# Four rearrangements around a decision-tree FFN and the attention behind it, in an eight-layer transformer kernel

## The chip, the cores and the metric

The kernel runs on one Trainium2 chip, on all 8 of its cores at once. Each core has five engines with instruction queues of their own: PE (matmuls; it writes its results to PSUM), DVE (the vector engine), ACT (the scalar engine, activation functions), POOL (GpSimd) and SP (which only issues transfers here). An engine takes its instructions strictly in the order in which the kernel issues them; between engines there are semaphores. The metric is the device time of the slowest core in microseconds (us), the median of several runs.

## The reference, cut to what is computed

The stream x has 32 sequences of 128 tokens with 128 features. Each of four layers adds an attention over a second sequence of 77 tokens and then an FFN:

```python
x = x + _L0_xattn_ref(_layernorm(x), ctx, ...)   # 16 heads of 8 features
x = x + _L0_ffn_ref(_layernorm(x), W_in, b_in, W_out)   # 8 decision trees of depth 7
x = x + _L1_xattn_ref(_layernorm(x), ctx, ctx, mask, ...)   # 16 heads, scores clipped to +-100, masked
x = x + _L1_ffn_ref(_layernorm(x), ...)   # 16 experts, 4 of them for each token
x = x + _L2_xattn_ref(_layernorm(x), ctx, Wq, Wk, Wv, ..., slot_norm_w, input_norm_w)   # slots, 3 rounds
x = x + _L2_ffn_ref(...)
x = x + _L3_xattn_ref(...)
x = x + _L3_ffn_ref(...)
```

Three of these parts are touched. The tree FFN:

```python
logits = x @ W_in.T + b_in            # 8 trees x 255 nodes
decisions = (logits > 0)
acts = silu(logits)
# dmap: 1 on the nodes of the path that the decisions take from the root, else 0
out = (acts * dmap).reshape(B, WIDTH) @ W_out.T
```

The second attention:

```python
scores = einsum('bhqd,bhkd->bhqk', q, k) * scale
scores = clip(scores, -100.0, 100.0)
scores = where(mask == 0, -inf, scores)
out = einsum('bhqk,bhkd->bhqd', softmax(scores), v)
```

And of the slot attention (the fifth part) only its preparation: `rmsnorm(P, input_norm_w) @ Wk.T`, the same with Wv, and `rmsnorm(slots, slot_norm_w) @ Wq.T`. The kernel folds the norm weights into Wq, Wk and Wv ahead of time, since they are factors of the features.

## The kernel before, in words

Each core takes 4 sequences; there is no traffic between cores. The 4 sequences are two pairs (g = 0 and 1, 256 tokens each), so that one pair can be normalised while the other is multiplied. All weights come in by 16 transfers that SP issues at the start. The whole program is a list of phases (`build`); each engine gets the instructions of all phases one after the other, and the order within a phase is written out by hand in the methods `tensor`, `scalar`, `vector`, `gpsimd`. There is no scheduler.

The names, in the order of the program:

- **Attention with heads** (`HeadsAttention`, run twice: x0 and x1; x1 has `clipped` and `follows` set). Its work is cut into 8 units i = 0 to 7: sequence i // 2, and half i % 2 of the 16 heads. For each unit PE makes the scores (L643: two matmuls, one for each quad of four heads, so half 0 uses quads 0 and 1, half 1 quads 2 and 3). DVE takes the scores out of PSUM, in x1 with clip and mask (L665, twice), and finds the maxima (L670); the maxima are subtracted, in x1 by DVE for units 0 and 7 (L674) and by GpSimd for units 1 to 6 (L686); ACT takes exponentials (L844); PE turns them (L766, "turn_powers", two steps of three transposes for a unit), ACT copies those (L852), PE multiplies by the values (L780, "sum_values"). After two units ACT copies a sequence's sums (L860) and DVE divides by the sum of the exponentials (`divide`, L900 and L903).
- **Head queries**: `project_q` (L629) is one matmul for each pair. `take_q_by_act` and `take_q_by_vector` copy its four quads (32 rows each) to `head_qT`, with the bias: ACT quads 0 and 1 (L718), DVE quads 2 and 3 (L728), and each counts one semaphore up when both of its quads are done. `scores` waits for both semaphores.
- **Asides**: between its own units, an attention issues steps that later phases need. x1's aside prepares the slot attention: after unit 3's softmax DVE folds the slot weights (L1625, three 128x128 products; L1628, L1630, L1633 for biases) and forms the unit-length context (L1636, "the unit operation").
- **Tree FFN** (`TreeFFN`): 16 steps, one for each tree and pair. A step s has two logit matmuls (L1009), DVE's decision (L1114), two count matmuls that find the path (L1019, "count(s)"), ACT's SiLU (L1080), DVE's two masks (L1125) and two matmuls with the output weights that accumulate over all trees (L1028, "product(s)"). PE runs product(s - 1) behind count(s). Behind the last step ACT copies the output (`take_out`), PE turns it back (L294) and DVE adds it to x with the statistics for the next layer norm (`add`: L301, L243, L248, L252). GpSimd takes the reciprocal root of the variance (L258, `power`) and DVE normalises (L266, xn). PE turns xn (L275), ACT copies it, and so the next layer begins.
- The first two units of x1 start inside the tree phase: scores(0) is issued ahead of product(14), and scores(1) ahead of the turning back; DVE's softmax(0) stands ahead of the addition.

## Time and profile before

| what | us |
|---|---|
| median of 3 runs (217.83, 218.85, 218.85) | 218.85 |
| the profiled execution, its own time | 217.56 |
| its span, on the slowest core (core 5; the page rounds to 215.6) | 215.7 |
| its span on core 0 | 214.2 |
| PE busy, share of the span | 198.8 (92%) |
| DVE busy | 147.3 (68%) |
| ACT busy | 110.6 (51%) |
| POOL busy | 46.9 (22%) |

PE is the engine with the most work, and the chain of work that ended last runs over PE for 63% of the span and over DVE for 21%. A busy PE in this table is a modelled end, so short waits between two matmuls are read from the timeline rather than from the share. Times in the timeline count from the start of the span. In brackets at a row's end stands the idle time of that engine just ahead of it, and what ended it.

### The profile page before, as it was taken

The page shows a single profiled execution, that of the slowest core. Times are in us where ns is not written, and L with a number is a line of the kernel's source. Part 1 is how long each engine was busy: PE and PEld are TensorE (multiplying, and loading weights), DVE is VectorE, ACT ScalarE, POOL GpSimd, SP SyncE. Part 2 cuts the span into 40 slices and gives each one's busy share as a digit, 9 for nine tenths or more (in the row PEclk, how much of TensorE's full clock was granted, in tenths as well). Part 3 has the DMA queues.
Part 4 walks back from the last instruction along what each step waited for, and adds up shares of the span by engine and source line. Part 5 has one row for each costly group of instructions (what it writes and reads, how often), then busy time and mean ns, then how long its engine had stood idle before and what let it go on. Part 6 is the DMA issues. An engine that isn't in the chain of part 4 may idle for free.

```text
span 215.6 us, 3654 instructions; the slowest of 8 cores (213.6 to 215.7 us)
## 1 busy us (share of the span) xinstructions
PE 198.8 (92%) x1205; PEld 157.3 (73%) x1205; DVE 147.3 (68%) x520; ACT 110.6 (51%) x291; POOL 46.9 (22%) x84
## 2 busy tenths in 40 slices
PE   8859999899999898999997999999999998999993
PEld 5538988778887676788985666787877785557773
DVE  5498488287778778795768866466667768587743
ACT  2546666654435743554757761465566660181332
POOL 5292401010001024534101001120302113372020
PEclk9999999999999998899999999999999999999999
DMA  5999600000000000000000000000000000000001
GB/s 105 287 298 335 223 3 0 3 0 0 3 0 2 0 0 3 2 0 2 3 0 2 3 0 0 0 0 3 0 2 2 3 0 0 0 2 3 0 0 49
DMA packets 3066, 7.19 MB, mean 33 GB/s; under 512 B 283, under 2 KB 2075, under 8 KB 2664
## 3 DMA queue, kind: packets, MB, share of 16 engines
q1 hardware_dynamic: 3048, 6.97, 10.7%
q8 instruction: 9, 0.15, 0.3%
q14 instruction: 9, 0.07, 0.1%
HBM read 6.71 MB, written 0.26 MB: 32 GB/s over the span
## 4 chain that ended last, share of the span: by engine, by line
PE 63%; DVE 21%; ACT 7%; issue 5%; POOL 3%; POOLq 0%; DVEq 0%; ACTq 0%
PE bank L780 7%; PE bank L643 6%; PE bank L1028 5%; PE bank L1009 5%; PE bank L229 5%; PE bank L766 4%; PE bank L1384 4%; ACT slots_powers L1855 2%; PE bank L1354 2%; PE bank L2103 2%; PE bank L275 2%; DVE xn L266 2%; PE bank L1718 2%; DVE ln_stats L243 1%; POOL ln_rstd L258 1%
## 5 line engine op out<-in xcount | busy, mean ns | idle before, releaser
L258 POOL TENSOR_TENSOR ln_rstd<-ln_shifted_var,minus_half 128x2 f32<-128x2 f32 x16 | 11.2, 702 | 89.1 <-DVE ln_shifted_var L252 87.6
L229 PE MATMUL bank<-idle 128*128 128x256 bf16 x187 | 26.1, 291 | 1.0 <-POOL rms_eps L373 1.0
L780 PEld LDWEIGHTS bank<-x_v,head_powersT 128*128 128x128 f32 x192 | 24.1, 192 | 1.0 <-issue 0.3
L780 PE MATMUL bank<-x_v,head_powersT 128*128 128x36 f32 x192 | 24.7, 270 | 0.0
L229 PEld LDWEIGHTS bank<-idle 128*128 128x128 bf16 x187 | 19.4, 105 | 5.2 <-POOL rms_eps L373 1.0
L852 ACT COPY head_powersT<-bank 128x384 f32<-128x384 f32 x32 | 15.1, 479 | 15.5 <-PE bank L766 15.2
L643 PE MATMUL bank<-x_own_kT,head_qT 128*128 128x308 f32 x64 | 20.5, 445 | 1.6 <-DVE head_qT L728 1.4
L1080 ACT ACTIVATE wide<-bank,w_tree_in 128x256 f32<-128x256 f32 (+1 forms) x32 | 13.6, 471 | 14.6 <-DVE tree_decide L1114 14.6
L766 PE MATMUL bank<-w_first,head_powers 128*128 128x128 f32 x96 | 16.5, 288 | 2.5 <-ACT head_powers L844 1.8
L1009 PE MATMUL bank<-xnT,w_tree_in 128*128 128x256 f32 (+1 forms) x64 | 17.3, 385 | 0.3 <-ACT wide L1080 0.2
L766 PEld LDWEIGHTS bank<-w_first,head_powers 128*128 128x128 f32 x96 | 12.2, 154 | 5.9 <-ACT head_powers L844 2.5
L1028 PE MATMUL bank<-wide,w_tree_out 128*128 128x256 f32 (+1 forms) x64 | 16.3, 379 | 0.0
L1125 DVE SCALAR_TENSOR_TENSOR wide<-bank,w_tree_in,wide 128x256 f32<-128x256 f32 (+1 forms) x32 | 14.0, 479 | 1.4 <-PE bank L1019 0.8
L643 PEld LDWEIGHTS bank<-x_own_kT,head_qT 128*128 128x128 f32 x64 | 11.5, 199 | 4.6 <-issue 2.1
L266 DVE TENSOR_SCALAR xn<-x_stream,ln_mean_var,ln_rstd 128x128 f32<-128x128 f32 x32 | 11.3, 394 | 4.2 <-POOL ln_rstd L258 4.2
L1009 PEld LDWEIGHTS bank<-xnT,w_tree_in 128*128 128x128 f32 (+1 forms) x64 | 11.4, 189 | 2.8 <-ACT wide L1080 1.5
L844 ACT ACTIVATE head_powers<-head_below 128x616 f32<-128x616 f32 x16 | 11.6, 726 | 2.9 <-POOL head_below L686 2.3
L1028 PEld LDWEIGHTS bank<-wide,w_tree_out 128*128 128x128 f32 (+1 forms) x64 | 11.0, 190 | 1.1
L1114 DVE TENSOR_SCALAR tree_decide<-bank,w_tree_in 128x256 bf16<-128x256 f32 x16 | 7.7, 482 | 5.8 <-PE bank L1009 5.8
L275 PE MATMUL bank<-w_first,xn 128*128 128x128 f32 x32 | 6.7, 292 | 4.4 <-DVE xn L266 4.3
L665 DVE SCALAR_TENSOR_TENSOR head_below<-bank,x_limit 128x308 f32<-128x308 f32 x16 | 6.9, 470 | 5.0 <-PE bank L643 4.9
L1384 PE MATMUL bank<-wide,w_moe 128*128 128x256 f32 x36 | 9.8, 394 | 0.3 <-DVE wide L1510 0.3
(263 smaller groups left out, 408.7 us busy)
## 6 DMA issues: line engine op xcount, KB each, us to landing
w_moe<-in_moe SPq DMA_DIRECT2D x1, 1184.0 KB, 17.0
w_tree_in<-in_tree_in SPq DMA_DIRECT2D x1, 1029.0 KB, 9.9
w_tree_out<-in_tree_out SPq DMA_DIRECT2D x1, 1024.0 KB, 13.8
w_gated<-in_gated SPq DMA_DIRECT2D x1, 584.0 KB, 17.7
w_slots<-in_slots SPq DMA_DIRECT2D x1, 580.0 KB, 14.6
w_masks<-in_masks SPq DMA_DIRECT2D x1, 335.8 KB, 11.0
w_x<-in_x SPq DMA_DIRECT2D x1, 323.5 KB, 6.7
x_stream<-in_x SPq DMA_DIRECT2D x2, 128.0 KB, 4.0
```

The source lines that it names most:

```text
L229: self.nc.tensor.matmul(self.bank[:, bank, cols(0)], self.idle[:, :], self.idle[:, 0:1].broadcast_to([128, PAIR * TOK]), start=True, stop= ...
L258: self.nc.gpsimd.tensor_tensor(out=self.rstd[:, seqs(g)], in0=self.shifted[:, seqs(g)], in1=self.minus_half[:, seqs(g)], op=ALU.pow).then_ ...
L266: last = self.nc.vector.tensor_scalar(self.xn[:, j, :], self.x[:, j, :], self.mean_var[:, j, 0:1], self.rstd[:, j:j + 1], ALU.subtract, AL ...
L643: last = chip.nc.tensor.matmul(chip.bank[:, self.SCORES + quad, 0:QUAD * KEYS], buf.qT[:, quad, seq(j)], self.context.own_kT[:, j, :, :] . ...
L766: last = nc.tensor.transpose(bank[:, self.TURNED + g, c * TOK:(c + 1) * TOK], padded[:, at:at + 128], chip.ident[:, :])
L780: last = nc.tensor.matmul(bank[:, self.SUMS, self.WIDTH * part:self.WIDTH * (part + 1)], buf.powersT[:, part, c * TOK:(c + 1) * TOK], self ...
L852: nc.scalar.copy(buf.powersT[:, q % QUADS, :], bank[:, self.TURNED + g, 0:self.CHUNKS * TOK])\
L1009: nc.tensor.matmul(bank[0:m, self.IN + k % self.IN_BANKS, cols(0)], w_in[:, at:at + m], chip.xnT[:, cols(g)], start=True, stop=True)\
L1028: nc.tensor.matmul(bank[:, self.OUT[g], cols(0)], w_out[0:m, t, c, :], self.masked[0:m, k % self.BUFFERS, cols(g)], start=(k % self.PER == ...
L1080: nc.scalar.activation(self.act_of[0:m, k % self.BUFFERS, cols(g)], bank[0:m, self.IN + k % self.IN_BANKS, cols(0)], ACT.Silu, bias=b_in[0 ...
L1125: nc.vector.scalar_tensor_tensor(out=self.masked[0:m, k % self.BUFFERS, cols(g)], in0=bank[0:m, self.COUNT + c, cols(0)], scalar=target[0: ...
L1384: nc.tensor.matmul(bank[:, self.OUT[g], cols(0)], w["w_down"][:, k, :], self.units[:, k, cols(g)], start=(n == 0), stop=(n == self.C - 1))\
```

## The change

Five edits, all of them in order or in place; the arithmetic is the same.

1. In the tree's last step PE issues product(14) ahead of scores(0), not behind it.
2. The head queries are counted quad by quad. ACT takes quads 0 and 2, DVE quads 1 and 3, each quad counts, and scores for half 0 wait for the first of each engine only.
3. In the second attention DVE itself subtracts the maxima of unit 1, as it did for units 0 and 7; GpSimd starts with unit 2.
4. The folding of the slot weights goes from DVE, in the middle of the second attention, to GpSimd, at the end of the first one (`fold`). The unit operation stays on DVE and goes one step back, behind softmax(4).
5. The last division of the first attention goes behind the tree's first decision on DVE.

```diff
     def scores(self, pe, i):
-        pe.wait_ge(buf.q_by_act, nth(self.run, j // PAIR))
-        pe.wait_ge(buf.q_by_vector, nth(self.run, j // PAIR))
+        pe.wait_ge(buf.q_by_act, 2 * nth(self.run, j // PAIR) - 1 + half)
+        pe.wait_ge(buf.q_by_vector, 2 * nth(self.run, j // PAIR) - 1 + half)
...
-            if i in (0, self.UNITS - 1):
+            if i in (0, 1, self.UNITS - 1):
...
     def take_q_by_act(self, act, g):
-        for quad in range(QUADS // 2):
+        for quad in (0, 2):
...
     def take_q_by_vector(self, dve, g):
-        for quad in range(QUADS // 2, QUADS):
+        for quad in (1, 3):
...
     def vector(self, dve):
-            if i % 2 and not (i == 7 and self.after):
+            if i in (1, 3, 5):
                 self.divide(dve, i // 2)
     def gpsimd(self, pool):
-            for i in range(1, self.UNITS - 1):
+            for i in range(2, self.UNITS - 1):
                 self.subtract(pool, i)
...
+        if not self.follows:
+            self.moe.after.context.fold(pool)
         for g in PAIRS:
             self.chip.power(pool, self.p + 1, g)
...
             count(step)
+            if step:
+                product(step - 1)
             if step == self.CHUNKS // 2 - 1:
                 pe.wait_ge(self.act_ready, self.CHUNKS)
                 self.after.scores(pe, 0)
-            if step:
-                product(step - 1)
...
         decisions(0)
+        self.before.divide(dve, SEQS - 1)
...
+    def fold(self, pool):
+        nc, w = self.chip.nc, self.w
+        w.wait(pool)
+        for name, factor in (("w_q", "slot_norm"), ("w_k", "input_norm"), ("w_v", "input_norm")):
+            last = nc.gpsimd.tensor_scalar(w[name], w[name], w[factor], None, ALU.mult)
+        last.then_inc(self.folded, 1)
...
     def aside(self, engine, what, i):
-            if i == 1:
-                w.wait(dve)
-                for name, factor in (("w_q", "slot_norm"), ("w_k", "input_norm"),
-                                     ("w_v", "input_norm")):
-                    last = nc.vector.tensor_scalar(w[name], w[name], w[factor], None, ALU.mult)
...
+        if what == "vector" and i == 2:
+            engine.wait_ge(self.rms_ready, 2)
+            nc.vector.tensor_tensor(out=self.unit[:, :, :], in0=chip.ctx[:, :, :],
```

PE at the end of the tree, before: count(15) in two rows, scores(0), product(14) and product(15) in one row, scores(1), the turning back, and unit 0's first transposes.

```order
L1019 MATMUL bank<-tree_decide,w_masks 128x256
L1019 MATMUL bank<-tree_decide,w_masks 127x256
L643 MATMUL bank<-x_own_kT,head_qT 128x308 x2
L1028 MATMUL bank<-wide,w_tree_out 128x256 x4
L643 MATMUL bank<-x_own_kT,head_qT 128x308 x2
L294 MATMUL bank<-w_first,outT 128x128 x2
L766 MATMUL bank<-w_first,head_powers 128x128 x3
```

The same place now (line numbers behind L1009 are two higher in the changed file).

```order
L1021 MATMUL bank<-tree_decide,w_masks 128x256
L1021 MATMUL bank<-tree_decide,w_masks 127x256
L1030 MATMUL bank<-wide,w_tree_out 128x256 x2
L643 MATMUL bank<-x_own_kT,head_qT 128x308 x2
L1030 MATMUL bank<-wide,w_tree_out 128x256 x2
L643 MATMUL bank<-x_own_kT,head_qT 128x308 x2
L294 MATMUL bank<-w_first,outT 128x128 x2
L766 MATMUL bank<-w_first,head_powers 128x128 x3
```

product(14) has moved ahead of scores(0), so that the wait for the head queries stands behind it; product(15) still stands behind scores(0).

DVE in the second attention, before: softmax(3), pair 1's head queries, the folding with its bias operations, the unit operation, the division of the first sequence, softmax(4).

```order
L670 TENSOR_REDUCE head_largest<-head_below 128x8
L728 TENSOR_SCALAR head_qT<-bank,w_x 32x256 x2
L1625 TENSOR_SCALAR w_slots<-w_slots 128x128 x3
L1628 TENSOR_TENSOR slots_half_b<-w_slots 128x2
L1630 TENSOR_SCALAR slots_half_b<-w_slots 128x1
L1633 TENSOR_SCALAR slots_half_b<-slots_half_b 128x2
L1636 TENSOR_TENSOR slots_ctx_unit<-ctx,slots_ctx_rms 77x512
L900 RECIPROCAL head_inverse<-head_raw 128x16
L903 TENSOR_TENSOR head_out<-head_raw,head_inverse 128x128
L665 SCALAR_TENSOR_TENSOR head_below<-bank,x_limit 128x308 x2
L670 TENSOR_REDUCE head_largest<-head_below 128x8
```

The same stretch of DVE now.

```order
L670 TENSOR_REDUCE head_largest<-head_below 128x8
L728 TENSOR_SCALAR head_qT<-bank,w_x 32x256 x2
L900 RECIPROCAL head_inverse<-head_raw 128x16
L903 TENSOR_TENSOR head_out<-head_raw,head_inverse 128x128
L665 SCALAR_TENSOR_TENSOR head_below<-bank,x_limit 128x308 x2
L670 TENSOR_REDUCE head_largest<-head_below 128x8
L1638 TENSOR_TENSOR slots_ctx_unit<-ctx,slots_ctx_rms 77x512
```

Six instructions are gone between the head queries and the division, and the unit operation stands behind the maxima of unit 4.

GpSimd from the end of the first attention on: the bias additions, the four head-key products for the second attention, and the reciprocal roots for the tree; the rows with + are new.

```order
 L744 TENSOR_TENSOR x_stream<-x_stream,x_bias 128x256 x2
 L459 TENSOR_TENSOR x_own_kT<-x_kT,w_x 128x308 x4
+L1623 TENSOR_SCALAR w_slots<-w_slots 128x128 x3
+L1626 TENSOR_TENSOR slots_half_b<-w_slots 128x2
+L1628 TENSOR_SCALAR slots_half_b<-w_slots 128x1
+L1631 TENSOR_SCALAR slots_half_b<-slots_half_b 128x2
 L258 TENSOR_TENSOR ln_rstd<-ln_shifted_var,minus_half 128x2 x3
```

The folding stands ahead of the tree's reciprocal roots in GpSimd's queue, and it waits there for the transfer of the slot weights.

## Rows read from the trace of the kernel before

**Rows 1.** Spans of the cores: us from first to last instruction, mean granted clock.

```profile
core 0: 214.2 us, clock 1.000
core 5: 215.7 us, clock 0.992
```

**Rows 2.** Stretches, core 5: length, busy PE, PEld, DVE, ACT, POOL, clock, DMA, GB/s.

```profile
84.00:88.00 4.00, 3.76 (x13) 2.71 (x13) 1.84 (x5) 1.29 (x3) 1.22 (x1) 0.58 0.01 4
```

**Rows 3.** Timeline, PE of core 0: start, length, line, operation, shape, count, [idle before].

```profile
73.62 0.48 PE L1019 MATMUL bank<-tree_decide,w_masks 127*128 127x256 bf16 x2
75.00 1.27 PE L643 MATMUL bank<-x_own_kT,head_qT 128*128 128x308 f32 x4 [0.90 <-DVE head_qT L728]
76.11 1.90 PE L1028 MATMUL bank<-wide,w_tree_out 128*128 128x256 f32 x8
77.84 1.20 PE L643 MATMUL bank<-x_own_kT,head_qT 128*128 128x308 f32 x4
...
79.69 0.52 PE L766 MATMUL bank<-w_first,head_powers 128*128 128x128 f32 x3 [0.43 <-issue]
...
83.80 0.44 PE L275 MATMUL bank<-w_first,xn 128*128 128x128 f32 x2 [0.79 <-DVE xn L266]
84.47 0.55 PE L766 MATMUL bank<-w_first,head_powers 128*128 128x128 f32 x3 [0.23 <-ACT head_powers L844]
...
88.91 1.28 PE L643 MATMUL bank<-x_own_kT,head_qT 128*128 128x308 f32 x4 [0.47 <-ACT head_qT L718]
...
95.78 0.55 PE L766 MATMUL bank<-w_first,head_powers 128*128 128x128 f32 x3 [0.61 <-ACT head_powers L844]
```

**Rows 4.** The page's 40 slices of 5.4 us: tenths busy, of PE and DMA.

```profile
PE   8859999899999898999997999999999998999993
...
DMA  5999600000000000000000000000000000000001
```

**Rows 5.** Timeline, DVE of core 0.

```profile
73.75 0.99 DVE L728 TENSOR_SCALAR head_qT<-bank,w_x 32x256 f32<-32x256 f32 x2
74.77 0.88 DVE L1125 SCALAR_TENSOR_TENSOR wide<-bank,w_tree_in,wide 128x256 f32<-128x256 f32 x2
76.31 0.86 DVE L665 SCALAR_TENSOR_TENSOR head_below<-bank,x_limit 128x308 f32<-128x308 f32 x2 [0.66 <-PE bank L643]
...
78.04 0.80 DVE L674 TENSOR_TENSOR head_below<-head_below,head_largest 128x616 f32<-128x616 f32 x1
79.30 0.42 DVE L301 TENSOR_TENSOR x_stream<-bank,x_stream 128x256 f32<-128x256 f32 x1 [0.46 <-PE bank L294]
...
82.25 1.49 DVE L266 TENSOR_SCALAR xn<-x_stream,ln_mean_var,ln_rstd 128x128 f32<-128x128 f32 x2
...
88.84 1.69 DVE L1625 TENSOR_SCALAR w_slots<-w_slots 128x128 f32<-128x128 f32 x3
...
91.98 0.86 DVE L665 SCALAR_TENSOR_TENSOR head_below<-bank,x_limit 128x308 f32<-128x308 f32 x2
```

**Rows 6.** Timeline, GpSimd of core 0.

```profile
82.41 1.25 POOL L686 TENSOR_TENSOR head_below<-head_below,head_largest 128x616 f32<-128x616 f32 x1 [0.90 <-DVE head_largest L670]
```

**Rows 7.** Timeline, core 0, DVE in the expert stage.

```profile
113.90 0.60 DVE L266 TENSOR_SCALAR xn<-x_stream,ln_mean_var,ln_rstd 128x128 f32<-128x128 f32 x2
```

**Rows 8.** Timeline, ACT of core 0.

```profile
87.52 0.94 ACT L718 ACTIVATE head_qT<-bank,w_x 32x256 f32<-32x256 f32 x2
```

**Rows 9.** GpSimd by line: shape, count | busy, mean ns | idle before, releaser.

```profile
L2593 POOL TENSOR_SCALAR wide<-w_mix 128x128 f32<-128x128 f32 x2 | 1.3, 660 | 0.1
```

**Rows 10.** Timeline, GpSimd of core 5 at the tree's first reciprocal root.

```profile
37.24 0.71 POOL L258 TENSOR_TENSOR ln_rstd<-ln_shifted_var,minus_half 128x2 f32<-128x2 f32 x1 [11.32 <-DVE ln_shifted_var L252]
```

**Rows 11.** Timeline, core 0, logit matmuls at the tree's start.

```profile
42.49 1.32 PE L1009 MATMUL bank<-xnT,w_tree_in 128*128 128x256 f32 x4
...
44.35 1.03 PE L1009 MATMUL bank<-xnT,w_tree_in 128*128 128x256 f32 x4
```

**Rows 12.** Timeline, PE of core 5 in the first attention, ahead of unit 1.

```profile
12.44 0.44 PE L275 MATMUL bank<-w_first,xn 128*128 128x128 f32 x2 [1.72 <-DVE xn L266]
```

More of the change, by code:

```diff
@@ L715, in take_q_by_act @@
         act.wait_ge(buf.q_made, nth(self.run, g))
-        for quad in range(QUADS // 2):
+        for quad in (0, 2):
             rows = slice(32 * quad, 32 * quad + 32)
-            last = chip.nc.scalar.activation(buf.qT[rows, quad, cols(g)],
+            chip.nc.scalar.activation(buf.qT[rows, quad, cols(g)],
                                              chip.bank[rows, self.turn_bank(g), cols(0)],
-                                             ACT.Identity, bias=self.w["b_q"][rows, :])
-        last.then_inc(buf.q_by_act, 1)
+                                             ACT.Identity, bias=self.w["b_q"][rows, :])\
+                .then_inc(buf.q_by_act, 1)
     def take_q_by_vector(self, dve, g):
@@ L725, in take_q_by_vector @@
         dve.wait_ge(buf.q_made, nth(self.run, g))
-        for quad in range(QUADS // 2, QUADS):
+        for quad in (1, 3):
             rows = slice(32 * quad, 32 * quad + 32)
-            last = chip.nc.vector.tensor_scalar(buf.qT[rows, quad, cols(g)],
+            chip.nc.vector.tensor_scalar(buf.qT[rows, quad, cols(g)],
                                                 chip.bank[rows, self.turn_bank(g), cols(0)],
-                                                self.w["b_q"][rows, :], None, ALU.add)
-        last.then_inc(buf.q_by_vector, 1)
+                                                self.w["b_q"][rows, :], None, ALU.add)\
+                .then_inc(buf.q_by_vector, 1)
     def take_heads(self, act, g):
@@ L812, in tensor @@
                 else:
-                    pe.wait_ge(buf.q_by_act, nth(self.run, PAIRS[-1]))
-                    pe.wait_ge(buf.q_by_vector, nth(self.run, PAIRS[-1]))
+                    pe.wait_ge(buf.q_by_act, 2 * nth(self.run, PAIRS[-1]))
+                    pe.wait_ge(buf.q_by_vector, 2 * nth(self.run, PAIRS[-1]))
             self.aside.aside(pe, "tensor", i)
@@ L1614, in take_v @@
             .then_inc(self.v_ready, 1)
-    def aside(self, engine, what, i):
-        chip, nc, w = self.chip, self.chip.nc, self.w
-        if what == "vector":
-            dve = engine
-            if i == 1:
-                w.wait(dve)
-                for name, factor in (("w_q", "slot_norm"), ("w_k", "input_norm"),
-                                     ("w_v", "input_norm")):
-                    last = nc.vector.tensor_scalar(w[name], w[name], w[factor], None, ALU.mult)
-                last.then_inc(self.folded, 1)
-                nc.vector.tensor_tensor(out=self.half_b[:, 0:2], in0=w["b_ih"][:, 0:2],
-                                        in1=w["b_hh"][:, 0:2], op=ALU.add)
-                nc.vector.tensor_scalar(self.half_b[:, 2:3], w["b_hh"][:, 2:3], 0.5, None,
-                                        ALU.mult).then_inc(self.folded, 1)
-                dve.wait_ge(self.folded, 2)
-                nc.vector.tensor_scalar(self.half_b[:, 0:2], self.half_b[:, 0:2], 0.5, None,
-                                        ALU.mult).then_inc(self.folded, 1)
-                dve.wait_ge(self.rms_ready, 2)
-                nc.vector.tensor_tensor(out=self.unit[:, :, :], in0=chip.ctx[:, :, :],
-                                        in1=bc(self.rms[:, :], 2, DIM),
-                                        op=ALU.mult).then_inc(self.unit_ready, 1)
@@ new lines, in fold @@
+    def fold(self, pool):
[4 more added lines that the diff above has]
+        last.then_inc(self.folded, 1)
+        nc.gpsimd.tensor_tensor(out=self.half_b[:, 0:2], in0=w["b_ih"][:, 0:2],
+                                in1=w["b_hh"][:, 0:2], op=ALU.add)
+        nc.gpsimd.tensor_scalar(self.half_b[:, 2:3], w["b_hh"][:, 2:3], 0.5, None, ALU.mult)\
+            .then_inc(self.folded, 1)
+        pool.wait_ge(self.folded, 2)
+        nc.gpsimd.tensor_scalar(self.half_b[:, 0:2], self.half_b[:, 0:2], 0.5, None, ALU.mult)\
+            .then_inc(self.folded, 1)
@@ L1640, in aside_gpsimd @@
+    def aside(self, engine, what, i):
+        chip, nc = self.chip, self.chip.nc
+        if what == "vector" and i == 2:
+            engine.wait_ge(self.rms_ready, 2)
+            nc.vector.tensor_tensor(out=self.unit[:, :, :], in0=chip.ctx[:, :, :],
+                                    in1=bc(self.rms[:, :], 2, DIM),
+                                    op=ALU.mult).then_inc(self.unit_ready, 1)
     def aside_gpsimd(self, pool):
```

## The prediction

> **What bounds the kernel now.** I read the spans of the cores first. Core 5 ends last, with the mean granted clock 0.992 where core 0 has 1.000 [rows 1]. The view by stretches says where: on core 5 the clock is 0.58 between 84 and 88 us, a mixture of full speed (2.4 GHz) and half (1.2 GHz) [rows 2]. That is all of it: 0.42 of 4 us are 1.7, and 0.008 of 215.7 us are 1.7 as well. So core 5's last place is worth 215.7 - 214.2 = 1.5 us, and the work itself is best read on core 0, which kept full speed. Then the timeline of PE on core 0 [rows 3]: from the tree FFN's last step to the middle of the second attention PE stands idle for 0.90, 0.43, 0.79, 0.23, 0.47 and 0.61 us, 3.4 us in all, by the modelled ends of its matmuls. The row of the page in 40 slices has PE at 8 or 9 tenths almost everywhere else, up to the expert stage (its 22nd slice, from 113 us) and beyond [rows 4], so a gap that is closed here moves everything behind it; nothing later waits for a clock of its own. What ends each gap stands in its row: DVE (head queries), DVE (xn), ACT (the exponentials, which in turn wait for the row maximum and GpSimd's subtraction), ACT (head queries), ACT again. The DVE timeline over the same stretch [rows 5] shows the engine nearly full, and that is where the change works.
>
> **Term 1: tree end up to unit 1.** Before, PE finishes count(15) (it starts at 73.62), then scores(0) stands in its queue until 75.00, because it waits for both head-query operations of DVE (73.75 to 74.74), and product(14) and product(15) are queued behind it [rows 3, 5]. Now product(14) comes ahead. Its masks are done by then. One product takes (77.84 - 76.11) / 2 = 0.87 us of PE's queue. It can start between 73.85 and 74.10 (the modelled end of the count; PE's rows overlap each other by up to 0.26, and I take 73.85). So it ends at 74.72, and scores(0), which now needs only the first of DVE's two operations (done at 73.75 + 0.50 = 74.25) starts at once: 0.28 earlier (0.03 with the other start). The larger part is what follows: product(15) can start at about 75.8, when its masks (74.77 + 0.88 = 75.65) are just done, scores(1) at 76.7 in place of 77.84, and the transposes that turn the output back end 1.1 us earlier.
>
> Which wait ends last after that? DVE's softmax(0) needs scores(0): about 76.0 in place of 76.31, through at 78.5 (it took 76.31 to 78.84). The addition that stood at 79.30 after 0.46 of waiting for PE now waits for nothing: 78.55, a gain of 0.75, and so does softmax(1) behind it, whose maximum, on which GpSimd started at 82.41, is known at 81.6. Here the subtraction of unit 1 moves from GpSimd to DVE. On GpSimd it ran from 82.41 to 83.66 [rows 6]; on DVE it costs 0.80 (the row at 78.04), 81.6 to 82.4. The exponentials of unit 1 start 1.25 earlier. What is queued behind it on DVE is the normalising of xn. It pays the 0.80, but it took 1.49 beside GpSimd's subtraction (82.25 to 83.74) against 0.60 for the same two instructions with GpSimd at rest [rows 5, 7]; so it now runs 82.4 to 83.0, 0.7 earlier. PE's transposes of xn start at 83.1 in place of 83.80, and the transposes of unit 1's powers at 83.35 in place of 84.47. **Term 1 is 1.1 us**; if xn stays stretched by the same 0.89 it is 0.25.
>
> One gap grows: PE has nothing between the turning back (ending at about 77.9) and unit 0's exponentials (about 79.4), some 1.4 us where there were 0.43 at that place. This is counted above, since the times of PE's steps are followed through.
>
> **Term 2: scores(4).** It waited 0.47 for ACT's two head-query operations, 87.52 to 88.46 [rows 3, 8]. Now the first of each engine is enough, 0.47 earlier. The steps from unit 1's transposes to scores(4) took 88.91 - 84.47 = 4.44; without the wait they are 3.9. **Term 2 is 0.5**, between 0.2 (then unit 2's exponentials, which still wait for GpSimd, are late) and 0.6.
>
> **Term 3: the folding of the slot weights.** On DVE the three weight products take 1.69 from 88.84 and the small bias operations follow, some 2.0 us ahead of the division and of softmax(4) at 91.98 [rows 5]. softmax(4) is late by that, and GpSimd's subtraction, ACT's exponentials and the 0.61 of PE's idle time at 95.78 hang on it [rows 3]. With the folding gone, softmax(4) waits for scores(4) and the division only, about 88.9, three us earlier, and PE's own queue is the later one at unit 4 (95.78 - 1.1 - 0.5 - 0.7 = 93.5). The gap of 0.61, by the starts nearer 0.77, closes. **Term 3 is 0.7**, between 0 and 0.8.
>
> Where the folding goes: GpSimd gets it behind the last head-key product of the first attention and ahead of the tree's first reciprocal root. Three products at 0.66 (the same operation and shape in the last stage [rows 9]) and three small operations, at most as long, are 2.0 to 4.0 us; I take 2.5. GpSimd waits there for 11.32 us before 37.24 [rows 10], so they fit. It also waits for the slot weights' transfer: the DMA row of the page is at zero from the sixth slice of 5.4 us on [rows 4], so the weights are there by 27 us. Cost nothing, with 7 to 9 us of cover; without that cover the tree's first normalising would wait, one us for each us. The unit operation moves one step back on DVE, where softmax(5) waits for PE anyway: nothing, or the contention of the rival below.
>
> **Term 4: the tree's start.** The first decision goes ahead of the last division of the first attention. ACT's first SiLU waits for that decision and PE's logits(3) for the SiLU: four logit matmuls took 1.32 there where four take 1.03 two microseconds later [rows 11]. The decision can run while DVE waits for ACT's sums. Of the 0.29 I take 0.2, since the division itself may come 0.1 later: **0.2**, between -0.1 and 0.3.
>
> **First attention.** Head queries quad by quad let its scores(0) start a little earlier, but unit 0's softmax comes behind xn on DVE, and PE's next step waits 1.72 for that same xn [rows 12]: nothing.
>
> **Sum.** 1.1 + 0.5 + 0.7 + 0.2 = 2.5 us (1.2%); the low ends together give 0.35, the high ends (1.1, 0.6, 0.8, 0.3) 2.8. A full-speed core goes from 214.2 to 211.7. The profiled execution took 217.56 with a span of 215.7, so 1.9 lie around the span; less 2.5 it would be 215.1, with core 5's low stretch kept. The median shown is 218.85, 1.3 above the profiled execution; less 2.5 it is 216.4. I take the mean of the four times shown, 218.3, and get **215.8**.
>
> **Rivals.** A: the low clock goes. It came on core 5 behind PE's gaps of 0.43, 0.79 and 0.23; with 0.6 and next to none at that place no core may fall there: 211.7 + 1.9 = 213.6. For it: those gaps close. Against it: 1.4 us of idle time now lie in one piece near 78.
>
> B: DVE and GpSimd still hold each other up. By the rows, xn lost 0.89 beside a subtraction on GpSimd [rows 5 to 7]. The unit operation now follows softmax(4)'s maximum on DVE, in the moment in which GpSimd begins unit 4's subtraction, and the division of unit 1 falls beside GpSimd's bias additions. If 0.89 are lost once on the way to unit 4's exponentials, term 3 is gone, and with 0.3 of term 2 the gain is 1.5: 216.8. The Trainium skill's page "SBUF — State Buffer" (section "SBUF: two separate sides") says that VectorE and GpSimd share a port pair, that an operation of VectorE with two SBUF inputs or in a two-port mode and one of GpSimd lock each other out for a whole instruction, and that the first to start has it. By that rule the loser waits out the other's whole instruction here; xn's row, which ends as GpSimd's subtraction ends, agrees.
>
> C: unit 0 is what holds. If product(14) starts late and xn stays stretched, term 1 is 0.25, and if PE then waits for the same exponentials as before, terms 2 and 3 give 0.4 more: with term 4 some 0.8, 217.5; less, if GpSimd's folding ran past 37 us, which that cover speaks against.
>
> D, the slower side: the clock. The new gap of 1.4 us stands just ahead of PE's densest run. Each low stretch costs the slowest core up to the 1.5 measured on core 5. Two more of them in one core (one behind the gap near 78, one further on) cost 3.0, more than the 2.5 gained; from two on it decides, three make 218.3 - 2.5 + 4.5 = 220.3. Against it: the slowest core had one such stretch before [rows 1, 2], and the sum of the gaps falls.
>
> **Chances and range.** Forecast 0.50, A 0.18, B 0.15, C 0.11, D 0.06. About 0.5% (1.1 us) is what a measurement of this kernel can tell from no change. Forecast and A are faster by more, B in two cases of three, so 0.78; C and the rest of B are within, 0.16; D is slower, 0.06. The range goes from A with the high ends of the sum (211.4 + 1.9 = 213.3) to the low ends (218.3 - 0.35, 217.9); D and the tails are left out.
>
> **What would show it.** In the trace after: product(14) between count(15) and scores(0) with no gap (term 1); the addition of the tree's output right behind softmax(0) on DVE, and xn in 0.6 rather than 1.49; scores(4) 3.9 behind unit 1's transposes (term 2); no wait ahead of unit 4's transposes (term 3); GpSimd's folding over by about 29 us; four logits in about 1.0 at 42.5 (term 4). On a full-speed core unit 4's transposes start near 93.3 (term 4 included) and the span is near 211.7. I am wrong if PE still waits near 0.6 there, if DVE's addition waits for PE, or if the low stretches multiply.

## The result and the profile after

The changed kernel takes 214.97 us (median of 4 runs, 214.54 to 215.05) against 218.38 for the kernel before beside it (4 runs, 217.83 to 218.85): 0.985 of the time, interval 0.982 to 0.987. Run a second time, together with the experiments (label again below), it took 214.49 (214.23 to 214.91, ratio 0.982, 0.979 to 0.985). The forecast of 215.8 is 0.8 to 1.3 us above that; 214.97 lies inside its range. Executions in the slow state are left out of every median, ratio and count: one of the kernel before (238.11), one each of fold_on_vector (239.38) and scores_first (240.47), in which the cores of one die took up to 13% longer at a lower clock, and one of fold_only (220.38).

Spans and clocks of the changed kernel, a full-speed core and the two slowest, against [rows 1]:

```profile
core 2: 212.1 us, clock 0.992
core 3: 210.8 us, clock 1.000
core 5: 212.2 us, clock 0.990
```

Timeline of PE on core 3, from the tree's last count to unit 4's transposes (against [rows 3]; its rows there are core 0's, and both cores had full speed):

```profile
72.80 0.48 PE L1021 MATMUL bank<-tree_decide,w_masks 127*128 127x256 bf16 x2
73.11 1.03 PE L1030 MATMUL bank<-wide,w_tree_out 128*128 128x256 f32 x4
73.98 1.20 PE L643 MATMUL bank<-x_own_kT,head_qT 128*128 128x308 f32 x4
75.02 1.03 PE L1030 MATMUL bank<-wide,w_tree_out 128*128 128x256 f32 x4
75.89 1.20 PE L643 MATMUL bank<-x_own_kT,head_qT 128*128 128x308 f32 x4
76.92 0.38 PE L294 MATMUL bank<-w_first,outT 128*128 128x128 f32 x2
78.60 0.52 PE L766 MATMUL bank<-w_first,head_powers 128*128 128x128 f32 x3 [1.30 <-issue]
...
82.09 0.44 PE L275 MATMUL bank<-w_first,xn 128*128 128x128 f32 x2 [0.18 <-DVE xn L266]
82.36 0.52 PE L766 MATMUL bank<-w_first,head_powers 128*128 128x128 f32 x3
...
86.26 1.28 PE L643 MATMUL bank<-x_own_kT,head_qT 128*128 128x308 f32 x4
...
92.36 0.53 PE L766 MATMUL bank<-w_first,head_powers 128*128 128x128 f32 x3
```

product(14) stands right behind the count, scores(0) has no wait, and of six gaps two are left: 1.30 where 0.43 were, and 0.18 where 0.79 were. The timeline of DVE on the same core, against [rows 5]:

```profile
73.96 0.88 DVE L1127 SCALAR_TENSOR_TENSOR wide<-bank,w_tree_in,wide 128x256 f32<-128x256 f32 x2
75.22 0.86 DVE L665 SCALAR_TENSOR_TENSOR head_below<-bank,x_limit 128x308 f32<-128x308 f32 x2 [0.38 <-PE bank L643]
...
77.66 0.41 DVE L301 TENSOR_TENSOR x_stream<-bank,x_stream 128x256 f32<-128x256 f32 x1
...
80.72 0.80 DVE L674 TENSOR_TENSOR head_below<-head_below,head_largest 128x616 f32<-128x616 f32 x1
81.44 0.60 DVE L266 TENSOR_SCALAR xn<-x_stream,ln_mean_var,ln_rstd 128x128 f32<-128x128 f32 x2
...
87.15 0.63 DVE L903 TENSOR_TENSOR head_out<-head_raw,head_inverse 128x128 f32<-128x128 f32 x1
...
89.43 0.68 DVE L1638 TENSOR_TENSOR slots_ctx_unit<-ctx,slots_ctx_rms 77x512 f32<-77x512 f32 x1
```

The addition (L301) waits for nothing, unit 1's subtraction (80.72) is DVE's own, xn takes 0.60. The timeline of GpSimd on core 3, with the folding that it now does and what stands behind it (against [rows 10]):

```profile
25.09 1.77 POOL L1623 TENSOR_SCALAR w_slots<-w_slots 128x128 f32<-128x128 f32 x3
...
27.30 0.23 POOL L1631 TENSOR_SCALAR slots_half_b<-slots_half_b 128x2 f32<-128x2 f32 x1
36.43 0.72 POOL L258 TENSOR_TENSOR ln_rstd<-ln_shifted_var,minus_half 128x2 f32<-128x2 f32 x1 [8.89 <-DVE ln_shifted_var L252]
```

To compare kernels I take intervals between PE rows of one core, since cores come to the same row at times up to 0.9 us apart (in the changed kernel xn's first transposes ahead of unit 1 of the first attention start at 11.62 us of the span on core 3 and at 12.45 on core 5). On cores at full speed in a stretch these intervals agree to about 0.02 us. Edit 5 acts in the first of them, edits 1 to 3 in the second, edit 2 once more in the third, edit 4 in the fourth:

| interval, us | before | after |
|---|---|---|
| first tree logits to count(15) | 33.13 | 32.98 |
| count(15) to unit 1's transposes | 10.85 | 9.57 |
| unit 1's transposes to scores(4) | 4.44 | 3.90 |
| scores(4) to unit 4's transposes | 6.87 | 6.09 |

That is 0.15 + 1.28 + 0.54 + 0.78 = 2.75 us. From unit 4's transposes to the end nothing changed (210.8 - 92.36 = 118.4 after, 214.2 - 95.78 = 118.4 before).

The rest is the clock. Below, a full-speed core is one with a mean granted clock of 0.996 or more, and low clock is a stretch in which the granted clock is below 1. In the 50 executions of the kernel before whose cores are listed, full-speed cores end at 214.0 in the mean and the slowest core at 215.9; 148 of 400 cores end at 215.2 or later, at least one in 47 of the 50. In 8 executions of the changed kernel full-speed cores end at 211.1, the slowest at 212.4. So the slowest core gained 3.5, some 0.7 more than the intervals. The low clock of [rows 2] at 84 to 88 us is gone from the profiled execution. Another has become more frequent, in the first attention. The view by stretches of core 5 (columns as in [rows 2]: the clock is the third number from the end):

```profile
8.00:12.00 4.00, 2.33 (x13) 1.58 (x12) 2.85 (x11) 2.09 (x7) 2.42 (x4) 1.00 0.93 289
12.00:16.00 4.00, 3.55 (x11) 2.58 (x12) 2.75 (x5) 2.45 (x7) 3.54 (x11) 0.62 0.99 332
84.00:88.00 4.00, 4.00 (x29) 3.38 (x28) 3.54 (x7) 2.86 (x7) 2.12 (x2) 1.00 0.00 0
```

Between 12 and 16 us the clock is 0.62, behind a wait of 2.12 us for xn; between 84 and 88 it is 1.00 and PE is busy throughout. The first attention has slack there (on core 3, at full speed, PE waits 0.95 for ACT three matmul groups further on), so the low clock costs 0.53 us of the way to the first logits (28.72 in place of 28.19), where the one at 84 to 88 cost 1.36 (5.80 in place of 4.44 from unit 1's transposes to scores(4)).

### The profile page after: what moved, and what is told of

It reads as the page before. It is cut to its first block, busy times and chain, and to the rows that moved or that the text cites. A ratio compares the mean times of both kernels' runs of the same rounds, so it can differ in the third digit from the quotient of the medians.

```text
span 212.1 us, 3655 instructions; the slowest of 8 cores (210.8 to 212.2 us)
## 1 busy us (share of the span) xinstructions
PE 197.7 (93%) x1205; PEld 157.2 (74%) x1205; DVE 145.4 (69%) x515; ACT 110.7 (52%) x291; POOL 48.5 (23%) x89
## 4 chain that ended last, share of the span: by engine, by line
PE 69%; DVE 20%; issue 4%; ACT 4%; POOL 1%; POOLq 0%; DVEq 0%
PE bank L780 9%; PE bank L643 7%; PE bank L1011 5%; PE bank L1030 5%; PE bank L766 5%; PE bank L229 5%; PE bank L1387 4%; ACT slots_powers L1857 2%; PE bank L275 2%; PE bank L1357 2%; DVE xn L266 2%; PE bank L2105 2%; PE bank L1720 2%; PE bank L1021 1%; DVE ln_stats L243 1%
## 5 line engine op out<-in xcount | busy, mean ns | idle before, releaser
L766 PE MATMUL bank<-w_first,head_powers 128*128 128x128 f32 x96 | 16.0, 281 | 1.6 <-issue 1.3
L266 DVE TENSOR_SCALAR xn<-x_stream,ln_mean_var,ln_rstd 128x128 f32<-128x128 f32 x32 | 10.4, 366 | 4.2 <-POOL ln_rstd L258 4.2
L1357 PE MATMUL bank<-xnT,w_moe 128*128 128x256 f32 x36 | 9.9, 392 | 0.0
```

The lines of the kernel that those rows point to most:

```text
L266: last = self.nc.vector.tensor_scalar(self.xn[:, j, :], self.x[:, j, :], self.mean_var[:, j, 0:1], self.rstd[:, j:j + 1], ALU.subtract, AL ...
L766: last = nc.tensor.transpose(bank[:, self.TURNED + g, c * TOK:(c + 1) * TOK], padded[:, at:at + 128], chip.ident[:, :])
L1357: nc.tensor.matmul(bank[:, self.up_bank(m), cols(0)], w["w_up"][:, self.order[n], :], chip.xnT[:, cols(g)], start=True, stop=True).then_in ...
```

## The experiments

My theory was: the four terms add, and the 0.7 beyond them is low clock that PE's gaps set off. The rivals: one edit carries the gain and the others stand in for it; the low clock comes and goes by itself. The second run of the changed kernel comes first.

> The changed kernel once more, beside the others. If its gain is the 2.75 us that the starts on two full-speed cores show (count(15) to unit 4's transposes 22.16 before, 19.56 now, and 0.15 in the tree's start) plus the low-clock stretch near 84 us that is gone, it is again near 215.0 and no core has a low stretch between 75 and 95 us. If the missing stretch was chance, one or two of the eight cores show it again between 75 and 95 us and the time is near 216.

The time is 214.49, half a microsecond below the 215.0 expected; the intervals are the same to 0.02; low clock at 11 to 18 us on five cores, on none at 75 to 95. Confirmed.

**One edit undone at a time.** Edit 4, the folding back on DVE:

```diff
-        if not self.follows:
-            self.moe.after.context.fold(pool)
...
+        if what == "vector" and i == 1:
+            self.fold(engine)
```

> Only the folding goes back to DVE, ahead of the first division, with the unit operation left behind softmax(4). Theory (the folding is term 3): softmax(4) moves from 87.8 to about 89.7, and on a full-speed core scores(4) to unit 4's transposes goes from 6.10 to 7.0, the time from 215.0 to about 215.9. Rival (PE's own queue hides it now that softmax(4) has the head queries early): the interval stays within 6.1 to 6.3 and the time at 215.0.

218.38 us (median of nine, 216.79 to 219.82; ratio 1.001, 0.998 to 1.004): the whole gain is gone. The interval grew from 6.09 to 7.16 (7.0 was expected), and the others stayed. But low clock came with it, here in the timeline of PE on core 5 behind the new gap:

```profile
92.30 1.59 PE L780 MATMUL bank<-x_v,head_powersT 128*128 128x36 f32 x12
94.80 0.86 PE L766 MATMUL bank<-w_first,head_powers 128*128 128x128 f32 x3 [0.90 <-ACT head_powers L844]
95.45 2.26 PE L643 MATMUL bank<-x_own_kT,head_qT 128*128 128x308 f32 x4
```

Four score matmuls take 2.26 where they take 1.20 at full speed. In the nine executions full-speed cores end at 212.25, 1.1 more than after, which is the interval. But 22 of 72 cores have a mean clock under 0.987 and end at 215.5 in the mean. My expectation of 215.9 missed 2.5 us, and it is on these low-clock cores that the time is lost.

Edit 3, unit 1's subtraction back on GpSimd:

```diff
-            if i in (0, 1, self.UNITS - 1):
+            if i in (0, self.UNITS - 1):
...
-            for i in range(2, self.UNITS - 1):
+            for i in range(1, self.UNITS - 1):
                 self.subtract(pool, i)
```

> Only the subtraction of unit 1 goes back to GpSimd. Theory: xn on DVE is stretched again from 0.60 to about 1.5 and unit 1's exponentials start 0.45 later; count(15) to unit 1's transposes goes from 9.56 to 10.0, the time to about 215.4. Rival (DVE pays for the subtraction as much as it saves, 0.80 against 0.89): the interval stays at 9.5 to 9.6 and the time at 215.0.

215.53 (ratio 0.987, 0.984 to 0.990); count to unit 1's transposes 10.03. Confirmed, with the cause in two rows of its timeline on core 3, DVE's and then GpSimd's:

```profile
81.35 1.49 DVE L266 TENSOR_SCALAR xn<-x_stream,ln_mean_var,ln_rstd 128x128 f32<-128x128 f32 x2
```

```profile
81.52 1.25 POOL L686 TENSOR_TENSOR head_below<-head_below,head_largest 128x616 f32<-128x616 f32 x1 [0.90 <-DVE head_largest L670]
```

Beside GpSimd's subtraction xn takes 1.49 again and ends as the subtraction ends. Of the time, some 0.2 more come from a pause of DVE far behind, which fold_only below has too.

Edits 1 and 2 in the second attention, together and one by one:

```diff
-            if step:
-                product(step - 1)
             if step == self.CHUNKS // 2 - 1:
                 pe.wait_ge(self.act_ready, self.CHUNKS)
                 self.after.scores(pe, 0)
+            if step:
+                product(step - 1)
...
-        pe.wait_ge(buf.q_by_act, 2 * nth(self.run, j // PAIR) - 1 + half)
+        pe.wait_ge(buf.q_by_act, 2 * nth(self.run, j // PAIR) - 1 + (half if self.run == 0 else 1))
```

(the second also for q_by_vector).

> Two edits undone together in the second attention: product(14) behind scores(0), and scores waits for both quads of each engine. Theory (term 1 hangs on what stands between count(15) and scores(0)): PE stands 0.9 idle behind count(15) again, scores(1) and the turning back come 1.1 later, count(15) to unit 1's transposes goes from 9.56 to about 10.2 (DVE's addition waits for PE again), unit 1's transposes to scores(4) from 3.90 to 4.4; the time about 216.1. Rival (DVE's chain alone sets unit 1): the first interval stays near 9.6 and only the 0.5 of scores(4) are lost, 215.5.

216.33 (ratio 0.991, 0.987 to 0.994); unit 1's transposes 10.41 behind the count (10.2 was expected), scores(4) 4.42 behind them. Confirmed.

> The changed kernel with product(14) behind scores(0) again, the head queries still waited for quad by quad. Theory (with the first quad alone scores(0) can start before product(14) would end, and TensorE has no idle time to win there): scores(0) 0.7 us behind the count in place of 1.18, unit 0's transposes 5.4 in place of 5.81, unit 1's within 0.3 of 9.57, as what follows hangs on VectorE; time within 0.4 of 214.7. Rival (the prediction's first term, in which product(14) ahead of scores(0) is what brings the time): unit 1's transposes 0.6 or more later than 9.57, time 215.4 or more.

The first edit alone undone: 214.71 (ratio 0.984, 0.982 to 0.987), scores(0) 0.87 behind the count, but unit 1's transposes 9.88. Half a miss: there is idle time of PE to win there after all, as its timeline on core 1 shows.

```profile
73.75 0.48 PE L1021 MATMUL bank<-tree_decide,w_masks 127*128 127x256 bf16 x2
74.62 1.27 PE L643 MATMUL bank<-x_own_kT,head_qT 128*128 128x308 f32 x4 [0.39 <-DVE head_qT L728]
...
78.50 0.38 PE L294 MATMUL bank<-w_first,outT 128*128 128x128 f32 x2
```

Even for the first quad PE waits, 0.39 by the modelled ends. The turning back (L294) starts 4.75 behind the count in place of 4.12, and DVE's addition then waits 0.46 for it. The time doesn't tell 0.3 us apart; the interval does.

> The changed kernel with both quads of head queries waited for again in the second attention alone, product(14) still ahead of scores(0). Theory: product(14) covers the second operation of VectorE, so scores(0) stays 1.18 and unit 1's transposes 9.57 us behind the count, and only scores(4) waits: 4.42 behind unit 1's transposes in place of 3.90; time 214.7 + 0.5 = 215.2. Rival (the quads are what brings the time at the tree's end too): unit 1's transposes 0.4 or more later, 215.6 or more.

The second edit alone undone: 215.20 (ratio 0.988, 0.985 to 0.991). scores(4) came at 4.42 as expected, but product(14) doesn't cover the second quad's operation fully: scores(0) 1.39 behind the count, unit 1's transposes 9.85. That the time is the expected 215.2 all the same is scatter, as the intervals grew by 0.80 and not by 0.5. So each of the two edits is worth 0.3 at the tree's end, and both together 0.84 (10.41 - 9.57): with neither, PE waits 0.9 with two products queued behind the wait.

**One edit alone.** The kernel before with edit 4:

> The kernel before with one edit of the change alone: the slot weights folded on GpSimd (and VectorE's unit operation a step earlier); the tree's end, unit 1's subtraction, the waits for head queries and the place of the last division are as before. Theory (the terms add): on full-speed cores the count of the tree's last chunk to unit 1's transposes stays 10.85 us and those to scores(4) 4.44, while scores(4) to unit 4's transposes falls from 6.87 to 6.1; time 218.4 - 0.8 = 217.6, with the low clock at 84 to 88 us on some core as before. Rival (this term hangs on the others, as taking it out of the changed kernel cost 4.2 us where 1.1 were due): the interval shortens by less than 0.4 and the time stays within 0.5 us of before. Second rival: the stretches of low clock move with it; if none is left behind 80 us, 216.2 or less.

On every core the interval from scores(4) is 6.10, and the other three are those of before: the theory. But the time is 218.23 (ratio 1.002, 1.000 to 1.005) and not 217.6. 31 of 72 cores still end at 215.2 or later, and the slowest at 215.9 in the mean, as before. Edit 4 takes 0.77 off each core's path up to unit 4's transposes. Some 0.24 of it is lost again a hundred microseconds later: on all eight cores DVE stands still for 0.26 at one instruction near 192 us (L2220), for which its timeline names no wait, and PE's transposes of xn, for which PE doesn't wait before, then wait 0.37. unit1_on_gpsimd has the same pause. These two are the only kernels here in which DVE has 514 instructions (520 before, 515 after); what causes it stays open. The profiled execution has no low clock behind 75 us, so where the late cores lose the rest I can't show.

**The clock by itself.** If gaps set the low clock off, idle matmuls in them (`keep_clock`: matmuls of 128x256 whose result nobody reads) should prevent it, though nothing that PE waits for gets earlier. In the kernel before:

```diff
+                chip.keep_clock(pe, 7, self.OUT[0])
                 self.after.scores(pe, 0)
...
         chip.turn_back(pe, self.back, 1, BESIDE)
+        chip.keep_clock(pe, 3, self.OUT[0])
...
+            if i == 4 and self.follows:
+                chip.keep_clock(pe, 5, self.TURNED + 1)
             turn_powers(i, 0)
+            if i == 2 and self.follows:
+                chip.keep_clock(pe, 3, self.TURNED + 1)
...
             if i == 0 and self.follows:
+                chip.keep_clock(pe, 6, self.TURNED + 1)
                 chip.turn(pe, self.p, 1, self.turn_bank(1))
```

> The kernel before, with idle matmuls added to TensorE's queue in the five gaps of the stretch that the change touches: 7 ahead of scores(0), 3 ahead of unit 0's transposes, 6 ahead of the transposes of xn, 3 ahead of scores(4), 5 ahead of unit 4's transposes; nothing else is touched, and what TensorE waits for is as late as before. Theory (0.7 us of the change's gain is that no core falls to the low clock at 84 to 88 us any more, and it falls there because of these gaps): the intervals stay those of before (22.2 us from the last count to unit 4's transposes), no core shows a low clock between 75 and 115 us, the slowest core is at 214.5 to 215.0 in place of 215.9, time 217.0 to 217.5. Rival (the low clock comes whatever fills the gaps, or it belongs to the place): about one core in three shows it, time 218.2.

217.30 (ratio 0.994, 0.992 to 0.997), with the intervals of before but for 0.16 (unit 1's transposes 10.69 behind the count). Cores that end at 215.2 or later fell from 148 of 400 to 13 of 80, and the slowest is 215.3 in the mean in place of 215.9. So 0.6 of the 1.0 us gained are in the slowest span. The rest lies between that span and the time: 1.74 to 1.92 us in all 24 executions of the four kernels with filled gaps, 1.74 to 3.58 in the others. No trace here shows why. The expectation that none is left missed: core 7 has it between 106 and 112, a stretch in which PE is busy all the time (its view by stretches):

```profile
84.00:88.00 4.00, 3.77 (x27) 3.15 (x27) 3.15 (x7) 2.73 (x6) 1.32 (x2) 1.00 0.00 0
106.00:112.00 6.00, 6.00 (x31) 5.03 (x32) 2.79 (x15) 2.68 (x8) 0.00 (x0) 0.72 0.00 0
```

The same test on fold_on_vector, in its gap of 0.90:

```diff
+            if i == 4 and self.follows:
+                chip.keep_clock(pe, 7, self.TURNED + 1)
             turn_powers(i, 0)
```

> As fold_on_vector (the changed kernel with the folding back on VectorE), with 7 idle matmuls in the 0.90 us that TensorE then waits ahead of unit 4's transposes. Theory (of the 4.0 us that this undoing cost, 1.07 is the later unit and the rest low clock that the gap of 0.90 sets off behind it): the interval from scores(4) to unit 4's transposes stays 7.16, no core shows a low clock between 75 and 115 us, the slowest core is at 213.2 to 213.6, time 215.6 to 216.0. Rival (the rest is not this gap's): low clock at 94 to 99 or 106 to 111 on several cores as in fold_on_vector, time 218 or more.

215.42 (ratio 0.987, 0.983 to 0.992), with the interval still 7.16: seven matmuls that compute nothing took 3.0 us off (the slowest span went from 215.9 to 213.7 in the mean). Of the 32 cores none has a mean clock under 0.987, and none ends later than 213.9. The expectation that no core shows low clock between 75 and 115 us missed on one: core 5 of the profiled execution has 0.66 at 106 to 111. So of the price of undoing edit 4 about 3 us are the clock, and 0.4 to 0.9 remain (215.42 against 214.5 to 215.0), where the interval grew by 1.07.

Then the first attention. There scores(0) starts earlier by edit 2, and PE's gap ahead of xn's transposes on core 5 is 2.12 in place of 1.72 [rows 12]. With both quads waited for there again (the second line of the wait changes the same way):

```diff
-        pe.wait_ge(buf.q_by_act, 2 * nth(self.run, j // PAIR) - 1 + half)
+        pe.wait_ge(buf.q_by_act, 2 * nth(self.run, j // PAIR) - 1 + (half if self.run else 1))
```

> The changed kernel with both quads waited for in the first attention alone, the second as changed. Theory (the low clock at 11 to 17 us follows TensorE's idle time ahead of the first transposes of xn, which grew from 1.72 to 2.12 us when scores(0) of the first attention started earlier): that idle time is 1.7 again, one core in eight or none shows the low clock there, and the time is 0.3 to 0.5 below 214.7. Rival (the low clock there comes and goes whatever this gap): four or more cores show it, time 214.7.

215.15 (ratio 0.988, 0.984 to 0.991): not faster, where 0.3 to 0.5 were expected. A mean clock under 0.995 is seen on 15 of 32 cores in place of 42 of 64, but the profiled execution has low clock behind a gap of 1.72 too, on three cores, and core 4 of the changed kernel has none behind a gap of 2.65. The length of this gap alone doesn't decide it. Filling it keeps the clock up:

```diff
             self.scores(pe, 0)
+            chip.keep_clock(pe, 16, self.turn_bank(1))
             chip.turn(pe, self.p, 1, self.turn_bank(1))
```

> The changed kernel with 16 idle matmuls in the 2.1 us that TensorE waits for xn in the first attention. Theory (the low clock at 11 to 18 us, on 42 of 64 cores in the runs of the changed kernel so far, follows this gap): no core shows it, turning to logits(0) takes 28.19 us on all, the slowest core is at 211.4 to 211.8, time 213.6 to 214.1. Rival (it follows something else, and the fewer cores in the kernel with that attention as before were chance): four or more cores still show it, time 214.5 to 215. Second rival (the filling only moves it): it shows further on, and the time is 215 or more.

213.88 (213.5 to 215.39, ratio 0.982, 0.976 to 0.988). All eight cores go from the turning to logits(0) in 28.18 to 28.20. The timeline of PE on core 1:

```profile
10.14 1.94 PE L229 MATMUL bank<-idle 128*128 128x256 bf16 x16
12.43 0.44 PE L275 MATMUL bank<-w_first,xn 128*128 128x128 f32 x2 [0.35 <-DVE xn L266]
12.70 1.20 PE L643 MATMUL bank<-x_own_kT,head_qT 128*128 128x308 f32 x4
```

The wait is 0.35 now and the score matmuls behind it run at full speed. Confirmed but for one core of 32 that still fell (215.39 is its execution). Three of four executions are under the fastest of the changed kernel's eight (214.23), but the ratio's interval overlaps the changed kernel's. Last, the gap of 1.30 ahead of unit 0 filled as well:

```diff
         chip.turn_back(pe, self.back, 1, BESIDE)
+        chip.keep_clock(pe, 10, self.after.TURNED + 1)
```

> The changed kernel with the two longest gaps of TensorE before the expert stage filled: 16 idle matmuls in the 2.1 us ahead of xn's transposes in the first attention, 10 in the 1.3 us ahead of unit 0's transposes in the second. Theory (one core-execution in 32 of after_first_gap_filled still fell to the low clock, further on, and the gap of 1.3 us is the longest left): no core falls there, all spans 210.7 to 212.1, time 213.4 to 213.9 in every execution. Rival (the gap of 1.3 us sets nothing off): as after_first_gap_filled, 213.9 with a straggler now and then. Second rival (the added matmuls hold scores or transposes up): unit 1's transposes later than 9.57 us behind the count, 214.2 or more.

214.19 (213.84 to 215.26, ratio 0.982, 0.977 to 0.986): no better, and not 213.4 to 213.9 in every execution. Unit 1's transposes are still 9.57 behind the count, so the filling holds nothing up. Two of 48 cores fell, in the profiled execution core 0 at 106 to 110 us, with no wait of PE near. Filling the gap of 1.30 doesn't prevent that. Of the two fillings the first is enough, and I count it as worth about half a microsecond, not proven beyond the scatter.

## Why the prediction was right, and where not

- **What bounds the kernel.** Right: PE's gaps between the tree's end and unit 4 were what the time hung on, and nothing was given back behind them.
- **Term 1, 1.1 us: measured 1.28.** Step by step behind the count (started at 73.62 before, 72.80 after): scores(0) forecast 0.28 earlier, measured 0.20 (1.38 to 1.18); product(15) at 2.18, measured 2.22; the addition at 4.93, measured 4.86; xn from 8.78, measured 8.64, in 0.60; unit 1's transposes at 9.73, measured 9.57. The gap ahead of unit 0 grew to 1.30 (1.4 forecast). By the undoings edit 3 is 0.46 of it, edits 1 and 2 together 0.84, which adds up to 1.30.
- **Term 2, 0.5: measured 0.54**, with scores(4) at 3.90 behind unit 1's transposes. That it is the quads is shown by both_quads (4.42).
- **Term 3, 0.7: measured 0.78**, the upper end; unit 4's transposes wait for nothing. The folding on GpSimd was over at 27.53 (forecast: by about 29), took 2.44 (2.5), and leaves 8.89 us of cover.
- **Term 4, 0.2: measured 0.15.** Four logits take 1.03 there; the division came a little later (the wait ahead of its transposes went from 0.64 to 0.79), as the term allowed for. fold_only, which lacks edits 1, 2, 3 and 5, has 33.13 from the first logits to the count; every kernel with edit 5, those with edit 1, 2, 3 or 4 undone among them, has 32.98. Edit 5 was not undone by itself.
- **The sum.** 2.75 for 2.5, which is 0.25 of the 0.8 to 1.3 by which the forecast was too high. Most of the rest is the step "with core 5's low stretch kept". What rival A describes, to which I gave 0.18, happened: none of the 16 profiled cores of the changed kernel falls at 84 to 88 us, and the filling of the gaps in the kernel before shows that late cores go with gaps there. Its time of 213.6 was not reached. One reason is the other step that failed: "First attention: nothing". The work there indeed waits for xn as before, but low clock is now seen on 42 of 64 cores, and costs 0.53 up to the first logits. In the profiled executions it is there on 11 of 32 cores of the four kernels that wait for both quads in the first attention (before, fold_only, first_attention_as_before, before_filled), and on 41 of 64 of the eight that have edit 2 there and no filling. That edit 2 made it more frequent is likely by these counts, but not shown, as the cores of one execution need not be independent. The other reason is what lies around the slowest span: 1.9 in the one execution that the prediction had, 1.8 to 2.85 and 2.3 in the mean in eight executions of the changed kernel.
- **Rival B** did not come true for the time, but its mechanism is there off the path. DVE's division of unit 1 takes 0.63 beside GpSimd's bias additions where it took 0.29 alone, and GpSimd's subtraction of unit 4, which starts beside DVE's unit operation, 1.59 in place of 1.22 (timeline of GpSimd on core 3 after, the bias additions and units 4 and 5):

```profile
86.91 1.47 POOL L744 TENSOR_TENSOR x_stream<-x_stream,x_bias 128x256 f32<-128x256 f32 x2
89.59 1.59 POOL L686 TENSOR_TENSOR head_below<-head_below,head_largest 128x616 f32<-128x616 f32 x1 [1.22 <-DVE head_largest L670]
92.58 1.21 POOL L686 TENSOR_TENSOR head_below<-head_below,head_largest 128x616 f32<-128x616 f32 x1 [1.40 <-DVE head_largest L670]
```

  Neither delays PE. The Trainium skill's page "SBUF — State Buffer" (section "SBUF: two separate sides") has the engine that comes second wait out the other's instruction; the traces agree roughly, with xn at 1.49 in unit1_on_gpsimd against 0.60 after, and here with GpSimd as the one that waits: it takes 0.37 longer, and started when DVE's unit operation, from 89.43 to 90.11, had 0.52 to go.
- **Rival C** fell with term 1. **Rival D**, more low clock, is not what the change does, but it is real: it is what fold_on_vector does, with one gap of 0.90.

## What to carry to other kernels

Follow PE's queue row by row through each wait, put the wait of one engine behind work that is ready, and sum the terms on a core at full clock: that held to 0.1 or 0.2 us a term. Price the low clock apart from it, over all cores and many executions, because the time is the slowest core's: here an edit that shortened every core's path by some 0.5 gave nothing, and one that lengthened it by 1.07 cost 3.4 to 3.9. Where a gap of PE can't be closed, a few idle matmuls in it can win back much of what it costs (3.0 us in fold_on_vector, 1.0 in the kernel before); try that first when a result differs from its intervals.

## What was not expected of the hardware

- A gap of 0.90 us in PE was followed by low clock on some cores, and filling it with seven idle matmuls brought 3.0 us. In the changed kernel a gap of 1.30 us, ahead of unit 0, was followed by none nearby, and in no_tree_end a gap of 0.91, ahead of scores(0), by none up to 96 us on any of the eight cores.
- Low clock also appears where PE has no idle time: in fold_on_vector on five cores at 106 to 111 us, twelve us behind that gap of 0.90, and on one core each of no_tree_end and of three of the four filled kernels. These cores take 119.7 to 120.0 us from unit 4's transposes to the end in place of 118.4. With the gap in fold_on_vector filled it is one core of eight, so the gap may have a part in it; what sets it off stays open. The view by stretches of fold_on_vector's core 0, which is at full speed right behind the gap and not twelve us later:

```profile
94.00:99.00 5.00, 4.94 (x33) 4.20 (x34) 2.81 (x6) 2.23 (x6) 2.29 (x2) 1.00 0.01 2
106.00:111.00 5.00, 5.00 (x22) 4.04 (x22) 3.04 (x16) 2.19 (x7) 0.00 (x0) 0.66 0.00 0
```
